# Routed experts on rows sorted by expert through memory, in a loop of one-expert tiles

## What was changed

The 16 routed units no longer run on all tokens. In the four batches only the four shared units run, and the order of the work on all engines is new. Each token's two choices get a place: a region of memory for each expert (REGION = 2176 rows) and in it the rank among that expert's rows, by matmuls with a triangular and an all-ones matrix. GpSimd writes the token's normalised row, with its expert and its number behind it, to both places (32 indirect writes of 128 rows). SyncE writes a padding row block behind each region's last row. Tables give each of 48 tiles of 128 rows its expert and its first row. Then a loop over the 48 tiles loads the tile, turns it, splits it, multiplies it with its expert's weights (chosen by a register that is read from the table), relu, square, turn, split, down products, and an indirect write of the 128 result rows by token and choice. Rows that are not the tile's expert's are aimed out of bounds. After the loop the results of both choices are loaded, multiplied by their weights and added to the rows. In the attention some buffers are moved into the new `rows` tensor; the work there stays the same.

```diff
--- before.py
+++ after.py
+    REGION, TILES, TOKENS = D.REGION, D.TILES, B * T
+    RW, KEY, ROW = E + 2, E, E + 1
+    BUFS = 4
...
         @block.sync
+            with sp.Fori(0, NE) as e:
+                tail = sp.value_load(M.tail_i[0:1, bass.ds(e, 1)], min_val=0, max_val=NE * REGION - P)
+                sp.dma_start(S.sorted[bass.ds(tail, P), :], M.padding[:, :]).then_inc(M.tails_stored, 16)
+            sp.wait_ge(M.tiles_known, 1)
+            sp.wait_ge(M.tails_stored, 16 * (NE + 1))
+            sp.wait_ge(M.scattered, 16 * 2 * B * TB)
+            def load_tile(k, j, first=False):
+                if not first:
+                    sp.wait_ge(M.tile_turned, k - BUFS + 1)
+                    sp.wait_ge(M.target_ready, k - BUFS + 1)
+                at = sp.value_load(M.row_table[0:1, bass.ds(k, 1)], min_val=0, max_val=NE * REGION)
+                sp.dma_start(M.rows[:, j, :], S.sorted[bass.ds(at, P), :]).then_inc(tile_loaded[j], 16)
+            for j in range(BUFS):
+                load_tile(j, j, first=True)
+            with sp.Fori(1, TILES // BUFS) as r:
+                for j in range(BUFS):
+                    load_tile(r * BUFS + j, j)
...
+                sp.dma_start(M.results[:, b % 2], S.results[b * T:(b + 1) * T].rearrange("(t p) c e -> p t (c e)", p=P)
+                             ).then_inc(results_loaded[b], 16)
...
         @block.gpsimd
+            def scatter(b):
+                pool.wait_ge(M.placed, b + 1)
+                for c in range(2):
+                    for t in range(TB):
+                        at = c * TB + t
+                        pool.indirect_dma_start(
+                            out=S.sorted[:, :], out_offset=bass.IndirectOffsetOnAxis(M.place_i[:, b, at:at + 1], 0),
+                            in_=K.rows[:, b * TB + t, 0:RW], in_offset=None).then_inc(M.scattered, 16)
...
+            for b in range(1, B):
+                if b + 1 < B:
+                    pool.wait_ge(K.mean_ready, b + 1)
+                    square(pool, D, K, M, b + 1)
+                activate(b, 0)
+                activate(b, 1)
+                scatter(b - 1)
+                activate(b, 2)
+                activate(b, 3)
+            scatter(B - 1)
...
+            def store_y(k, j):
+                pool.wait_ge(M.y_copied, k + 1)
+                pool.wait_ge(M.target_ready, k + 1)
+                stand(pool, M.passed)
+                pool.indirect_dma_start(
+                    out=S.results.rearrange("n c e -> (n c) e"),
+                    out_offset=bass.IndirectOffsetOnAxis(M.target[:, j:j + 1], 0),
+                    in_=M.y[:, j, :], in_offset=None,
+                    bounds_check=2 * TOKENS - 1, oob_is_err=False).then_inc(y_stored[j], 16)
+            with pool.Fori(0, TILES // BUFS) as r:
+                for j in range(BUFS):
+                    store_y(r * BUFS + j, j)
...
         @block.scalar
+            def step(r, j, first=False, last=False):
+                k = r * BUFS + j
+                if not (first and j == 0):
+                    copy_y(k - 1, (j - 1) % BUFS, r if j else r - 1)
+                act_high(k, j, alone=first and j < 2)
+                if not (last and j == BUFS - 1):
+                    tile_relu(k + 1, j + 1, alone=first and j < 1)
+                if not (last and j >= BUFS - 2):
+                    x_high(k + 2, j + 2)
...
         @block.vector
+            def weigh(b):
+                w = M.weight[:, b]
+                link(dve.tensor_tensor(M.picked[:, :, :, :], M.hot[:, b], both(M.score[:, :, :]), ALU.mult))
+                link(dve.tensor_reduce(w.rearrange("p c t -> p (c t)"), by_choice(M.picked[:, :, :, :]), AX.X, ALU.add))
+                link(dve.tensor_tensor(M.top_val[:, :], w[:, 0], w[:, 1], ALU.add))
+                link(dve.tensor_scalar(M.top_val[:, :], M.top_val[:, :], 1e-20, None, ALU.add))
+                link(dve.reciprocal(M.top_val[:, :], M.top_val[:, :]))
+                link(dve.tensor_tensor(w, w, M.top_val[:, :].unsqueeze(1).to_broadcast([P, 2, TB]), ALU.mult))
+                link(dve.tensor_tensor(M.top_key[:, :, :], M.hot[:, b, 0],
+                                       M.expert_f[:, :].unsqueeze(1).to_broadcast([P, TB, NE]), ALU.mult))
+                link(dve.tensor_reduce(entries(K.rows, b * TB, TB)[:, :, KEY], M.top_key[:, :, :], AX.X, ALU.add))
...
+            def place(b):
+                dve.wait_ge(M.ranked, b + 1)
+                link(dve.tensor_tensor(M.place[:, :, :], rank_view(),
+                                       M.region_f[:, :].unsqueeze(1).to_broadcast([P, TB, NE]), ALU.add))
+                link(dve.tensor_tensor(M.picked[:, :, :, :], M.hot[:, b], both(M.place[:, :, :]), ALU.mult))
+                link(dve.tensor_reduce(M.place_f[:, :, :].rearrange("p c t -> p (c t)"),
+                                       by_choice(M.picked[:, :, :, :]), AX.X, ALU.add))
+                dve.tensor_copy(M.place_i[:, b, :], M.place_f[:, :, :].rearrange("p c t -> p (c t)")
+                                ).then_inc(M.placed, 1)
...
+            for b in range(B):
+                nxt = b + 1 < B
+                if nxt:
+                    heads_low(dve, D, K, M, b + 1)
+                low(b, 0)
+                groups(b)
+                low(b, 1)
+                if nxt:
+                    add_rows(dve, D, K, M, b + 1)
+                    row_stats(dve, D, K, M, b + 1)
+                choose(b)
+                if nxt:
+                    norm_rows(dve, D, K, M, b + 1)
+                low(b, 2)
+                weigh(b)
+                place(b)
+                if nxt:
+                    rows_low(dve, D, K, M, b + 1)
+                if b + 1 == B:
+                    dve.wait_ge(M.consts_made, 9)
+                    tables()
+                low(b, 3)
+                if b + 2 < B:
+                    mean_square(dve, D, K, M, b + 2)
+                    head_scale(dve, D, K, M, b + 2)
+                    norm_heads(dve, D, K, M, b + 2)
+                add_shared(b)
...
+            def aim(k, j, uses):
+                if not (isinstance(uses, int) and uses == 0):
+                    dve.wait_ge(y_stored[j], 16 * uses)
+                dve.wait_ge(tile_loaded[j], 16 * (uses + 1))
+                dve.scalar_tensor_tensor(M.target[:, j:j + 1], M.rows[:, j, KEY:KEY + 1],
+                                         M.tile_key[:, bass.ds(k, 1)], M.rows[:, j, ROW:ROW + 1],
+                                         ALU.not_equal, ALU.add).then_inc(M.target_ready, 1)
+            def step(r, j, first=False, last=False):
+                k = r * BUFS + j
+                act_low(k, j)
+                if not (last and j == BUFS - 1):
+                    tile_square(k + 1, j + 1, alone=first and j < 1)
+                if not (last and j >= BUFS - 2):
+                    x_low(k + 2, j + 2)
+                    aim(k + 2, (j + 2) % BUFS, r if j < 2 else r + 1)
...
+            def combine(b):
+                dve.wait_ge(results_loaded[b], 16)
+                if b == 0:
+                    dve.wait_ge(M.shared_added, 2 * B)
+                for c in range(2):
+                    if c:
+                        dve.wait_ge(M.combined, 2 * TB * b + TB)
+                    for t in range(TB):
+                        row = entry(K.x_sb, b * TB + t)
+                        dve.scalar_tensor_tensor(row, M.results[:, b % 2, t, c * E:(c + 1) * E],
+                                                 M.weight[:, b, c, t:t + 1], row, ALU.mult, ALU.add
+                                                 ).then_inc(M.combined, 1)
...
         @block.tensor
+            for b in range(B):
+                nxt = b + 1 < B
+                if b:
+                    up(b, 0)
+                if nxt:
+                    turn_heads(pe, D, K, M, b + 1)
+                up(b, 1)
+                turn_logits(b)
+                down(b, 0)
+                if nxt:
+                    pe.wait_ge(M.scored, b + 1)
+                    project_heads(pe, D, K, M, b + 1)
+                up(b, 2)
+                down(b, 1)
+                up(b, 3)
+                if nxt:
+                    turn_rows(pe, D, K, M, b + 1)
+                down(b, 2)
+                rank(b)
+                down(b, 3)
+                if nxt:
+                    logits(b + 1)
...
+            def unit(k):
+                return bass.ds(pe.value_load(M.unit_table[0:1, bass.ds(k, 1)], min_val=NS, max_val=NX - 1), 1)
+            def at_unit(w, e, columns):
+                return w[:, e, columns].rearrange("p o x -> p (o x)")
+            def turn_tile(k, j, alone=False):
+                pe.wait_ge(tile_loaded[j % BUFS], 16 * (k // BUFS + 1) if isinstance(k, int) else
+                           16 * (round_of[0] + j // BUFS + 1))
+                if not alone:
+                    pe.wait_ge(M.tile_low, k - 1)
+                for c in range(KC):
```

(202 more changed lines are left out.)

487 lines of the change are left out of this document (252 added, 235 removed).

## What the kernel has to compute

```python
x = x + attention(layernorm(x))                       # [4, 512, 256]
h = layernorm(x).reshape(-1, 256)                     # 2048 tokens
scores = sigmoid(h @ router_weight.T)                 # [2048, 16]
idx = top2_of_best_groups(scores + e_bias)            # [2048, 2]
w = scores[idx] / (scores[idx].sum(-1) + 1e-20)
combine = zeros(2048, 16).at[tokens, idx].add(w)
h1 = einsum('th,ehi->tei', h, w_up)                   # w_up [16, 256, 128]
a = relu(h1) ** 2 * combine[:, :, None]
routed = einsum('tei,eih->th', a, w_down)             # w_down [16, 128, 256]
shared = relu(h @ shared_up) ** 2 @ shared_down       # 256 -> 512 -> 256
out = x + routed + shared
```

## Where the time went without the edit

| | |
|---|---|
| median of 3 runs | 753.14 us (752.65 to 758.26) |
| the profiled execution: its own time, its span | 755.35 us, 753.6 us |
| mean granted TensorE clock | 0.907 of full |
| PE busy | 639.3 us (85%) |
| DVE busy | 485.4 us (64%) |
| ACT busy | 357.7 us (47%) |
| POOL busy | 283.5 us (38%) |
| chain that ended last | PE 21%, DVE 13%, issue 4%, ACT 2%, DMA 1% |

### Profiler output for the unedited kernel

The page is one execution under the profiler, slowest core; times in us unless marked ns, Lnnn a source line. Parts: engine busy times, 40 slices in busy tenths (PEclk is TensorE's granted clock), DMA queues, the critical chain, the costliest instruction groups (busy, mean ns, idle before and its releaser), DMA issues. The chain is left out here.

```text
span 753.6 us, 13182 instructions
## 1 busy us (share of the span) xinstructions
PE 639.3 (85%) x4122; PEld 388.4 (52%) x4123; DVE 485.4 (64%) x829; ACT 357.7 (47%) x543; POOL 283.5 (38%) x437
## 2 busy tenths in 40 slices
PE   3999888898898888999997876789798879897996
PEld 2874333333333333344443454666676657675774
DVE  5748556566566565677765326677677768676764
ACT  3542456555556565566665532234433434343342
POOL 6000344444435444444443343334333433242442
PEclk9995669889889898899996869899999999999999
DMA  9682772222222222222221101611232114211430
GB/s 316 252 294 59 252 273 79 69 88 65 78 65 89 77 79 69 67 65 65 64 65 30 58 1 30 99 57 41 53 104 64 36 44 102 64 42 32 124 98 29
DMA packets 47684, 68.51 MB, mean 91 GB/s; under 512 B 4817, under 2 KB 27873, under 8 KB 47649
## 3 DMA queue, kind: packets, MB, share of 16 engines
q1 hardware_dynamic: 45984, 67.02, 29.6%
q10 hardware_dynamic: 1664, 1.07, 0.5%
HBM read 46.31 MB, written 21.23 MB: 90 GB/s over the span
## 5 line engine op out<-in xcount | busy, mean ns | idle before, releaser
L860 DVE TENSOR_REDUCE attend_neg_max<-ps_a 128x2 f32<-128x1024 f32 (+3 forms) x256 | 204.1, 821 | 123.7 <-PE ps_a L953 122.7
L727 POOL TENSOR_SCALAR_AFFINE_SELECT attend_probs<-attend_probs 128x512 f32<-128x512 f32 x128 | 80.2, 639 | 198.9 <-ACT attend_probs L791 103.1
L1185 POOL TENSOR_TENSOR experts_act<-experts_relu,experts_weight 128x512 f32<-128x512 f32 x64 | 85.9, 1342 | 147.8 <-ACT experts_relu L1251 126.7
L791 ACT ACTIVATE attend_probs<-ps_a 128x1024 f32<-128x1024 f32 x128 | 125.5, 1022 | 17.4 <-PE ps_a L938 16.9
L1125 DVE TENSOR_TENSOR qk_ring<-experts_act,qk_ring 128x512 fp32r<-128x512 f32 x76 | 85.6, 1127 | 69.1 <-ACT qk_ring L1257 66.6
L949 PE MATMUL ps_a<-qk_ring 32*128 32x384 f32 (+3 forms) x512 | 100.6, 432 | 20.2 <-ACT attend_probs L791 17.9
L1251 ACT ACTIVATE experts_relu<-experts_ps_h 128x512 f32<-128x512 f32 x80 | 47.8, 597 | 141.4 <-PE experts_ps_h L89 141.4
L979 PE MATMUL attend_ps_pv<-attend_probs,v_ring 128*17 128x512 f32 (+3 forms) x1024 | 106.7, 492 | 2.4 <-POOL attend_probs L727 2.4
L938 PE MATMUL ps_a<-qk_ring 32*128 32x384 f32 (+3 forms) x512 | 97.1, 424 | 6.8 <-issue 4.6
L938 PEld LDWEIGHTS ps_a<-qk_ring 32*128 32x128 f32 x512 | 47.6, 207 | 93.3 <-issue 58.3
L87 PE MATMUL experts_ps_o<-qk_ring,ffn_h 128*128 128x512 f32 x160 | 70.3, 439 | 17.7 <-DVE qk_ring L1125 17.1
(11 more groups left out here) (174 smaller groups left out, 878.9 us busy)
## 6 DMA issues: line engine op xcount, KB each, us to landing
qk_ring<-qk_halves SPq DMA_DIRECT2D x32, 512.0 KB, 3.3
experts_weight<-comb_rows SPq DMA_DIRECT2D x64, 256.0 KB, 3.3
qk_halves<-ffn_h SPq DMA_DIRECT2D x16, 512.0 KB, 5.8
qk_halves<-project_pads SPq DMA_DIRECT2D x8, 512.0 KB, 12.7
qk_halves<-ffn_l SPq DMA_DIRECT2D x16, 256.0 KB, 5.2
values<-v_stage SPq DMA_DIRECT2D x4, 544.0 KB, 6.8
v_ring<-values SPq DMA_DIRECT2D x32, 68.0 KB, 1.8
attend_weights<-in_L_ffn_w_up_dram SPq DMA_DIRECT2D x16, 128.0 KB, 2.1
```

Source lines behind the costliest of these rows:

```text
L727: pool.affine_select(out=view, in_=view, pattern=[[0, SH], [1, P]], compare_op=ALU.is_ge, fill=0.0, base=0, channel_multiplier=-1).then_in ...
L791: act.activation(M.probs[:, u], ps, ACT.Exp).then_inc(M.exp_done, 1)
L860: ins = dve.tensor_reduce(M.neg_max[:, j % 2, tile, s:s + 2], ps[:, :, col:col + (tile + 1) * P], AX.X, ALU.max, negate=True)
L1185: pool.tensor_tensor(M.act[:, n % 2, :], M.relu[:, n % 2, :], M.weight[:, e % 4, :], ALU.mult).then_inc(M.weighted, 1)
```

## A guess before measuring

The prediction kept the attention's end at about 440 us and took VectorE's work and waits to bound the batches, and each tile's serial chain the loop. 440 + 141 + 20 + 154 + 23 = 778 us, range 725 to 850.

## On the chip

Slower: a run takes 8.8% more time than it did.

The changed kernel took 821.6 us (median of 4 runs, 819.13 to 823.02) against 754.16 us before (now four runs); the ratio is 1.0881 (95% interval 1.0829 to 1.0933). It is slower by about 67 us where 24 were forecast.

A forecast was written before the change was run, and what follows sets the result against it.

The forecast's parts named there:

- 64 of 80 unit passes go, and what replaces them takes longer: Experts after the attention: 64 of 80 passes of 3.9 us go, about 214 us of TensorE work; three new parts replace them.
- Four batches in 141 us: Shared units only, before the loop: 37 us a batch for three batches and 30 for the last, VectorE busy 31 each.
- Tables, last indirect writes and first load in 20 us: Between batches and loop: tables over 48 x 16 entries, the last eight indirect writes and the first load, 20 us.
- A tile in 3.2 us, the loop in 154: Loop over tiles: turn, split and multiply before the next turn, about 3.2 us a tile, 154 us in all.
- four hand-overs: In each tile of the loop: four hand-overs between engines, included in its about 3.2 us.
- An indirect write or a register load of over 3 us a tile as the slow case: In the loop: either one costing over 3 us a tile, which no row shows, would give 830 us.
- fast case of 715: Batches near VectorE's 31 us each and tiles of 2.5 us, gaps filled by down products and turns: 715 us.
- Fetching, sums and stores in 23 us: After the loop: fetching results, 32 weighted sums at about 0.45 us and the last store, 23 us.
- the start: The attention's end, where the expert part begins, taken at about 440 us.

## Afterwards

### Why the prediction was right in direction and wrong in size

The main cause of the measured outcome: the loop over 48 one-expert tiles takes 163 us, because TensorE runs in it at a granted clock of 0.50 and reads the expert's number from a table into a register ahead of the up and the down products. With the expert fixed, so that no number is read, and two unused matmuls a tile, with which the clock was 1.00, a tile took 2.10 us instead of 3.31 and the kernel 764.5 us instead of 821.6, 1.4% over the kernel before. So some 56 of the 67 us lie there. The trace shows where, in a chain that repeats from tile to tile. From the first up product until ScalarE begins to split the next turned rows it took 2.03 us at the lower clock and 1.17 at the higher; the two splits, on ScalarE and VectorE, took 0.82 in both; until the next up products it took 0.50 us with the read and 0.06 without. Another 13 us lie in the 16 padding stores: issued from two queues instead of one, with nothing else changed, they let the kernel end at 807.1 us.

Of the forecast's sum, 440 + 141 + 20 + 154 + 23 = 778 us, the term that failed most is the four batches: 158 us were measured where 141 were taken. The padding stores had no term, and the tile's 3.2 us had none for the lower clock and none for the register reads. Point by point:

- *64 of 80 unit passes go, and what replaces them takes longer.* Right: 378 us after the attention instead of 314, though TensorE's busy time there fell from 267 to 238 us.
- *Four batches in 141 us.* Here the sum was furthest off. From the attention's end to the last shared sum it was 165.7 us, 7.5 of them the tables, so 158. From first low half to first low half the first three batches took 41.5, 41.5 and 39.9 us where 37 were taken. VectorE was busy for 25 us of the first two: its work was overrated (31), and the time in which it waits for other engines underrated (6 taken, 16 measured). The last batch, 23 us without the tables, was shorter than its 30. And the 12 us from the attention's end to the first batch's first low half were no term at all. What makes the waits so long was not shown.
- *Tables, last indirect writes and first load in 20 us.* It was 7.5 + 21.2 us, 9 over. The padding stores had no term. One store every 1.67 us made 26.8 us, which ended 16 us after the shared sums, the last other work of this stage; splitting them gave 13 us back.
- *A tile in 3.2 us, the loop in 154.* Nearly the time (3.31 and 163), but by luck. That each tile is turned, split and multiplied before the next turn may begin was right, and so were 0.4 us a split (0.37 and 0.42 measured). But it took weight loads of 188 ns, those of the higher clock, and what is left of its 3.2 us, some 0.9 to 1.2, it gave to four hand-overs. With that clock and no reads a tile takes 2.10 us, and in the chain of that kernel the hand-over between the splits takes 0.03 us and the one to the products 0.06. So the hand-overs were put far too high, and the lower clock (weight loads of 333 ns, 0.86 us a tile) and the reads (0.44), which were no terms, filled the difference.
- *An indirect write or a register load of over 3 us a tile as the slow case.* The indirect write was harmless, 0.98 us of GpSimd in a tile of 3.31. The register reads cost 0.40 us a tile (2.91 us with the expert fixed alone), not 3. Nor do the forecast's figures for its two sides fit together: 830 us is 52 over 778, which is 1.1 us a tile and not 3, and its fast case of 715 lies outside the range, which starts at 725.
- *Fetching, sums and stores in 23 us.* It was 28.4: a sum took 0.48 us where 0.45 was taken, and VectorE waited from the last tile's write at 788.5 to 796 for the first results.

The terms' errors have one sign but the first: the start 1.4 us early, batches 17 late, tables and pause 9, loop 9, end 5; together 39 us, from 778 to the span of 817. The forecast change of 24 us was a small difference between two stretches of over 310 us, and what was left out could only add to the new one.

Open: whether the lower clock, 0.76 on average, lengthens the batches too. Up to fourteen unused matmuls of 512 columns in a batch left both the clock and the time as they were (819.7 us). What brings the clock down in the loop and not in the kernel before is open as well. The fixed expert takes away the read and the register's address together, so which of them costs the 0.44 us is not known. The removal of the reads together with split stores was not tried; the two gains, 56 and 13 us, add up to a little more than the whole loss of 67.

### What to carry to other kernels

When a change replaces long matmuls by short ones with waits between them, cost TensorE at both levels of its clock: what rows show of it under dense work need not hold in the new stage. Give each register read and each transfer with an address from a register a term of its own, also on queues that seem idle, and ask what waits behind the last of them. Look for the chain that repeats from one round of the loop to the next and add up its rows: here they give the 3.35, 2.91 and 2.05 us of three kernels. Try cures together as well as alone: unused matmuls and a fixed expert gave 18 and 21 us alone and 56 together. With the unused matmuls alone, they and the reads stood in one engine's queue, and that queue set the pace instead of the chain.

### What the runs showed of the hardware

- TensorE's granted clock did not follow its busy time in the profile. In the loop with the expert fixed TensorE was busy for 117.2 of 120 us and the clock stayed at 0.50 (1.2 GHz); in the kernel before, busy for 267 of 314 us, it was 0.96. Four more matmuls of 384 columns a tile brought it to 1.00 in the loop, and so did two with the expert fixed. The Trainium skill, TensorE: Matmul & The Clock Gate, Part 1: The HAM clock gate, says that a gate passes a share of the pulses by how busy the engine has recently been, and knows two levels. The two levels agree with the trace; the busy time that the profile shows is, by these rows, not what decides between them.
- A product of 128 columns took as long as one of 256. At a clock of 0.50 the up products (128 columns) start 0.21 us apart, and the last two down products (256 columns) too; only the first down product has 0.36 us to the next, against 0.27 for the first up product. Each has its own weight load; that the load is what fills the shorter one's time was not tested.
- SyncE needed 1.67 us for each store whose address it read from a table, of which the issue itself was 0.34 us. With half of them on ScalarE's queue at the same time it was 1.84 us for each of SyncE's and 1.56 for each of ScalarE's.
- Products behind a read of a register started 0.50 us after the split that they waited for, and 0.06 us after it where the address was fixed.
- An indirect write of 128 rows of about 1 KB held GpSimd for 0.96 us, with 0.30 us to the next.
